# Splitting the up weights on ScalarE instead of by casting loads, in an attention and mixture-of-experts layer

**Profile.** The page is one execution under the profiler, slowest core; times in us unless marked ns, Lnnn a source line. Parts: engine busy times, 40 slices in busy tenths (PEclk is TensorE's granted clock), DMA queues, the critical chain, the costliest instruction groups (busy, mean ns, idle before and its releaser), DMA issues.

```text
span 95.8 us, 1059 instructions; the slowest of 8 cores (92.9 to 95.8 us)
## 1 busy us (share of the span) xinstructions
PE 82.1 (86%) x323; PEld 58.4 (61%) x323; DVE 57.4 (60%) x135; ACT 42.6 (44%) x61; POOL 33.3 (35%) x51
## 2 busy tenths in 40 slices
PE   6997868950789999999999999999999777777990
PEld 2335647720467997988888885665587444444860
DVE  5206422003722518896990990767889999999651
ACT  3310032200639005746999988957799800000000
POOL 6002600086664400002999508595222222220000
PEclk9999555579555555599999999999999999999999
DMA  0889999999993000000298004164956555664003
GB/s 15 160 258 272 271 303 287 302 370 323 295 261 114 0 0 3 0 0 0 29 330 298 7 3 176 43 219 157 322 181 219 219 219 221 243 241 171 0 0 110
DMA packets 5477, 15.91 MB, mean 166 GB/s; under 512 B 864, under 2 KB 1376, under 8 KB 5472
## 3 DMA queue, kind: packets, MB, share of 16 engines
q0 software_dynamic: 2880, 10.09, 31.7%
q1 hardware_dynamic: 2304, 5.29, 18.4%
q10 hardware_dynamic: 288, 0.46, 1.8%
HBM read 9.29 MB, written 0.26 MB: 100 GB/s over the span
## 4 chain that ended last, share of the span: by engine, by line
PE 50%; DMA 16%; DVE 16%; issue 7%; POOL 5%; ACT 3%; SPq 0%; DVEq 0%; POOLq 0%; ACTq 0%
PE banks L848 10%; DMA up_hi<-in_up 10%; PE banks L854 9%; PE banks L849 9%; DVE g_lo L630 8%; DMA x_s<-in_x_tok 6%; PE banks L880 5%; PE banks L822 4%; DVE own L623 3%; PE banks L871 2%; PE banks L892 2%; PE banks L900 2%; POOL up_lo L325 1%; PE banks L811 1%; POOL up_hi L383 1%
## 5 line engine op out<-in xcount | busy, mean ns | idle before, releaser
L325 POOL TENSOR_TENSOR up_lo<-up_raw,up_hi 128x512 fp32r<-128x512 f32 (+1 forms) x7 | 9.9, 1434 | 21.9 <-DVE vw L709 11.8
L848 PE MATMUL banks<-x_hi,up_hi 128*128 128x512 f32 x34 | 16.4, 482 | 0.6 <-ACT x_hi L471 0.6
L623 DVE TENSOR_TENSOR own<-own,banks 128x1024 f32<-128x1024 f32 x11 | 13.1, 1214 | 5.0 <-ACT own L491 5.0
L487 ACT ACTIVATE own<-banks 128x1024 f32<-128x1024 f32 x13 | 13.1, 1037 | 6.2 <-PE banks L854 6.1
L849 PE MATMUL banks<-x_hi,up_lo 128*128 128x512 f32 x34 | 14.3, 422 | 0.0
L854 PE MATMUL banks<-x_lo,up_hi 128*128 128x512 f32 x34 | 14.3, 427 | 0.0
L491 ACT ACTIVATE own<-own 128x1024 f32<-128x1024 f32 x13 | 13.5, 1062 | 0.0
L892 PE MATMUL banks<-g_lo,dn_hi 128*128 128x512 f32 x24 | 8.3, 426 | 3.6 <-DVE g_lo L630 3.6
L630 DVE TENSOR_TENSOR g_lo<-own,g_hi 128x1024 fp32r<-128x1024 f32 x8 | 9.9, 1250 | 0.0
L888 PE MATMUL banks<-g_hi,dn_hi 128*128 128x512 f32 x24 | 9.9, 412 | 0.0
L889 PE MATMUL banks<-g_hi,dn_lo 128*128 128x512 f32 x24 | 9.5, 397 | 0.0
(11 more groups left out here) (152 smaller groups left out, 122.0 us busy)
## 6 DMA issues: line engine op xcount, KB each, us to landing
g_hi<-own POOLq DMA_DIRECT2D x8, 512.0 KB, 2.9
dn_raw<-in_dn SPq DMA_DIRECT2D x4, 512.0 KB, 14.4
g_hi<-up_raw POOLq DMA_DIRECT2D x4, 512.0 KB, 2.9
dn_hi<-in_dn POOLq DMA_DIRECT2D x3, 512.0 KB, 5.1
up_raw<-in_up SPq DMA_DIRECT2D x2, 512.0 KB, 7.9
up_hi<-in_up POOLq DMA_DIRECT2D x2, 512.0 KB, 6.8
up_raw<-in_up SPq DMA_DIRECT2D x1, 640.0 KB, 10.0
up_hi<-in_up POOLq DMA_DIRECT2D x1, 640.0 KB, 6.8
```

The source lines that it names most:

```text
L325: eng.tensor_tensor(up_lo[:, UP_PIECES[p], :], up_raw[:, UP_PIECES[p], :], up_hi[:, UP_PIECES[p], :].bitcast(F32), ALU.subtract).then_inc( ...
L487: act.activation(act_t[j], h_ps[SLOT_OF[j]], ACT.Relu).then_inc(s_relu, 1)
L623: dve.tensor_tensor(act_t[j], act_t[j], weight.unsqueeze(1).to_broadcast([P, PAIR, NTOK]), ALU.mult).then_inc(s_g[j], PAIR)
L848: pe.matmul(h, up_hi[:, i, :], x_hi[:], start=True, stop=False)
```

**Starting point.**

| | before |
|---|---|
| time, median of 3 | 97.15 us |
| profiled execution, span of the slowest core (core 0) | 95.8 us |
| spans of the 8 cores | 92.9 to 95.8 us |
| busy: TensorE / VectorE / ScalarE / GpSimd | 82.1 / 57.4 / 42.6 / 33.3 us |
| chain that ended last, DMA up_hi | 10% of the span |

**Task.**

```python
# x: (64, 64, 128); one head of width 8, tiled 16 times; 64 experts, 8 of them used per token
q = layernorm(x) @ Wq + bq;  k = ctx @ Wk + bk;  v = ctx @ Wv + bv
s = (q @ k.T) / sqrt(128)
s = (s - mean(s)) / (std(s, ddof=1) + 1e-8) + where(mask, -1e-32, 0)
x = x + tanh(g_xattn) * (tile(softmax(s) @ v, 16) @ Wout + bout)

f = layernorm(x)
scores = sigmoid(f @ router_w.T)
# groups of 8 experts: the 4 groups with the largest sum of their top two (scores + bias),
# then the top 8 experts in them; weights = 2.5 * scores / sum of the chosen scores
routed = sum over experts e of combine[:, e] * (relu(f @ up_w[e]) ** 2 @ down_w[e])
shared = relu(f @ shared_up_w) ** 2 @ shared_down_w
out = x + tanh(g_ffn) * (routed + shared)
```

**Patch.** The high parts of the up weights are no longer loaded: ScalarE copies them from the plain weights into fp32r, piece by piece, at fixed places of its program. The plain weights are requested at once behind the small inputs, and the load of the packed parameters moves from SyncE's queue to ScalarE's. GpSimd computes sigma ahead of all low parts, and its later low parts wait for the first gated product instead of the combine weights. The routed weights are transposed behind pair 6, not 9. Of TensorE's warm-up products, the seven after the first eight are gone.

```diff
-ROUTED_WEIGHTS = 9
+ROUTED_WEIGHTS = 6
-WARM = [8, 6, 1, 0, 0]
+WARM = [8, 0, 0, 0, 0]
+UP_HI_AFTER = {1: 5, 2: 6, 3: 7}
...
@@ up_low
             for c in within(UP_PIECES[p], UP_CHUNKS):
                 eng.wait_ge(l_up[c], 16)
-                eng.wait_ge(l_uphi[c], 16)
+            eng.wait_ge(s_uphi[p], 1)
...
@@ block.sync
-            for dst, src, s in ((pa_s, pa, l_pa), (x_s, x_tok, l_x), (xT, xT_in, l_xT), (mask_u8, mask, l_mask)):
+            for dst, src, s in ((x_s, x_tok, l_x), (xT, xT_in, l_xT), (mask_u8, mask, l_mask)):
                 sp.dma_start(dst[:], src).then_inc(s, 16)
-            sp.wait_ge(l_ctx, 16)
...
@@ block.gpsimd
-            def up_high(c):
-
-                pool.dma_start(up_hi[:, UP_CHUNKS[c], :], up[:, UP_CHUNKS[c], :]).then_inc(l_uphi[c], 16)
-
-            pool.wait_ge(l_ctx, 16)
-            up_high(0)
-            up_high(1)
-            up_low(pool, 0)
-            up_high(2)
-            up_high(3)
-
             pool.wait_ge(s_var, 1)
             pool.tensor_tensor(sigma[:], var_s[:], pos_half[:], ALU.pow).then_inc(s_sigma, 1)
 
             pool.wait_ge(s_rz, 1)
-            up_high(4)
-            for p in range(1, UP_LO_EARLY):
+            for p in range(UP_LO_EARLY):
                 up_low(pool, p)
...
-            pool.wait_ge(s_comb, NT)
+            pool.wait_ge(s_g[0], PAIR)
             up_low(pool, UP_LO_EARLY + 1)
...
@@ block.scalar
-            for dst, src, s in ((ctxT, ctxT_in, l_ctx), (pb_s, pb, l_pb)):
+            for dst, src, s in ((pa_s, pa, l_pa), (ctxT, ctxT_in, l_ctx), (pb_s, pb, l_pb)):
                 act.dma_start(dst[:], src).then_inc(s, 16)
...
+            def up_high(p):
+
+                for c in within(UP_PIECES[p], UP_CHUNKS):
+                    act.wait_ge(l_up[c], 16)
+                act.copy(up_hi[:, UP_PIECES[p], :], up_raw[:, UP_PIECES[p], :]).then_inc(s_uphi[p], 1)
...
             act.copy(qT[:], qT_ps).then_inc(s_qT, 1)
+            up_high(0)
...
             values(0)
+            up_high(1)
+            up_high(2)
...
                 act.copy(pT[0:SEQ, i, 0, :], pT_ps[i][0:SEQ]).then_inc(s_pT0, 1)
 
+            up_high(3)
...
             act.preload_act_table_set("sigmoid_and_others")
+            up_high(4)
...
                 relu(j)
+                if j in UP_HI_AFTER:
+                    up_high(UP_HI_AFTER[j])
```

More of the change, by code:

```diff
@@ L282, in build @@
         s_ctxv, s_kcb = sem("s_ctxv"), sem("s_kcb")
-        l_uphi = [sem(f"l_uphi{c}") for c in range(len(UP_CHUNKS))]
+        s_uphi = [sem(f"s_uphi{p}") for p in range(len(UP_PIECES))]
         s_uplo = [sem(f"s_uplo{p}") for p in range(len(UP_PIECES))]
```

**Outcome.** Run time went down by 5.9%.

The changed kernel takes 91.34 us (median of 4 runs, 91.08 to 91.49) against 96.97 us for the kernel before in the same comparison: ratio 0.941, 95% interval 0.935 to 0.947. The forecast was 91.5 us.

A forecast was written before the change was run, and what follows sets the result against it. The prediction took VectorE to bound the last third, its unbroken run starting with the sixth pair's square. Sum: 97.15 - 3.9 (sigma) - 1.0 (clock) + 0.5 (copies) - 1.2 (contention) = 91.5 us, 8 in 10 between 88.7 and 94.3.

The forecast's parts named there:

- The wait for sigma: Ahead of the dense stage: sigma at about 14.8 us, exponentials at 19.8 instead of 23.7 us, 3.9 us off.
- The clock: TensorE's gap from 20.46 to 24.32 us closes, so its clock may rise earlier: 1 us off, missing warm-up products set against it.
- The warm-up products: TensorE's early chain: their absence stands against the earlier clock, within its 1 us, and returns in the strongest slower case.
- The copies' cost: ScalarE's copies between relus, some 2 us, fit mostly into its waits for TensorE: 0.5 us taken back.
- Less contention on GpSimd: Later low parts on GpSimd are less contended: 1.2 us off.
- the argument that I used for the routed weights: Routed weights three pairs earlier only move gating that then waits for the sixth pair's square on ScalarE; no size given.
- The other side: TensorE at half clock early and 3 us longer in dense stage, copies delaying 2.5 us: about 98.5 us; slower chance 0.04.

**Why the prediction was right, and which terms were not.**

**The outcome and its cause.** The change made the kernel 5.6 us faster, from 96.97 to 91.34 us, because sigma, a 1 us GpSimd instruction that the softmax waits for, no longer stands behind a low part that waits for a casting load from HBM. The kernel before with this one instruction moved ahead, and nothing else, took 90.55 us. The changed kernel with sigma alone made late again took 97.86 us. All other parts of the change together gain nothing beside it. One of them, the removal of the warm-up products, does harm; with these put back the changed kernel took 89.51 us, so the rest gains about 1 us. A wait of that size stands in the kernel before with only sigma moved: ScalarE's relu of pair 10, which overwrites the plain up weights, waits there 1.13 to 1.32 us on all eight cores for GpSimd's last low part, and in the changed kernel on none. Which of the other parts removed it no run separates.

The point to which all of this is carried is the sixth pair's square on ScalarE. VectorE works from it to the end almost without a break, and what comes behind it takes 36.5 to 36.6 us on the slowest core of every kernel here.

**The wait for sigma: right in kind, too large in its direct part.** I had forecast sigma at 14.8 us and the exponentials at 19.8 instead of 23.7 us, which was to be 3.9 us. Sigma ran at 14.88 us, the exponentials at 20.58, 3.14 us earlier. The missing 0.8 us is the early chain, the work up to the scores' variance: I took its last step to come when it came before, at 13.59 us, and it came at 14.63. That ScalarE and TensorE would then set the start, and no longer sigma, was right: VectorE began the softmax inputs at 17.63 us.

**The clock: right in direction, mis-sized.** I counted 1 us for a clock that rises earlier without the gap in TensorE's work. The step from exponentials to the first dense product shrank from 5.13 to 3.60 us, that from there to the scaled logits from 6.46 to 5.16 us, 2.8 us in all. With sigma made late in the changed kernel both were back at 5.12 and 6.46 us. In that run TensorE had been busy 1.45 of the 5 us before 25 us and then ran at a granted clock of 0.50, the lower level of 1.2 GHz, until 40 us. Its eight attention products took 2.05 us and not 1.13. A part of the first step, which no run separates, is that TensorE's second centring product, 1.22 us, then stands ahead of the transposes.

**The warm-up products: named only as a risk, a cost in fact.** I netted the removal of seven of TensorE's warm-up products into that 1 us. Put back, they brought the kernel to 89.51 us, against 91.1 to 91.3 us without them, 1.6 to 1.8 us. Without them the eight key products took 1.87 us and not 1.06, the eight query products 1.85 and not 1.04, and all that follows came later (slowest cores; two of the eight cores had 1.06 us without them too). That TensorE idles for 2.3 us ahead of the key products without them, at no cost by a busy share, is what misleads. On the page "TensorE: Matmul & The Clock Gate" (Part 1, What's actually happening) the Trainium skill says that a slow clock is TensorE's default and that activity releases it; these two runs agree, with 1.87 and 1.06 us for the same eight products.

**The copies' cost: 0.5 us forecast, about that measured, but in another place.** I expected ScalarE's copies of the up weights to hold up the relus. Instead they cost ahead of the dense stage: from the variance to the first dense product it took 9.55 us with the two copies in front of the exponentials, and 9.08 us with none, in the kernel before with only sigma moved. From there to the sixth square it took 28.59 us with copies and 29.30 us in that other kernel, whose relu of pair 10 had the wait for the last low part told above. So no cost of the copies shows there; the two kernels differ in other parts too, and the copies alone were not tried.

**Less contention on GpSimd, 1.2 us: this step failed.** I counted 1.2 us for later low parts that are less contended. The last three took 1.30 and 3.59 us before and 1.29 and 3.14 us after, but ScalarE's relu that waits for them waited in neither kernel. VectorE did get faster beside them: the shared experts' gated product, in two halves, took 4.79 us before and 1.29 us after. The halves, before and after (shortest, median and longest in ns):

```profile
L621 DVE TENSOR_TENSOR own<-own,ctxT x2: 1271/2432/3593, 45.5 to 46.7; 128x512 f32<-128x512 f32 x2
...
L622 DVE TENSOR_TENSOR own<-own,ctxT x2: 684/689/694, 39.5 to 40.1; 128x512 f32<-128x512 f32 x2
```

On the page "SBUF — State Buffer" (Who interferes with whom) the Trainium skill says that a VectorE instruction with two SBUF inputs contends with a GpSimd instruction that reads SBUF. Both inputs of this one lie in SBUF, and the trace agrees for the first half, 1.27 us beside a low part and 0.69 us with GpSimd idle. The second half, 3.59 us, began at 46.7 us, while GpSimd issued loads; its next low part began only at 47.80, when this half would have been over at 0.69 us. So the low parts alone do not explain it, and no run shows what held it.

Nothing of this reached the end, because VectorE then waits 3.85 us for the sixth square. From that square to the end it is 36.56 us before and 36.53 us after, and 36.54 to 36.55 us in the kernel before with only sigma moved and in the changed kernel with sigma late or with the warm-up products back. I should have put the gain at zero, by the argument that I used for the routed weights, that work made earlier only waits for this square. For those it held: behind pair 9 again the kernel took 91.28 us. Low parts count only where the relu waits for them, as it does, for 1.3 us, once sigma alone is moved.

**The sum.** Forecast: -3.9 - 1.0 + 0.5 - 1.2 = -5.6 us. On the slowest cores of the two profiles: +1.04 us until the variance, -4.18 us from there to the exponentials, -1.53 us from there to the dense stage, -1.30 us to the logits, -0.50 us to the sixth square, together -6.47 us, and 95.8 - 89.3 = 6.5 us. That the sum came so close to 5.6 us is luck: the clock term was 1.8 us too small, while the direct wait was 0.8 us and the contention term 1.2 us too large. The profiles' 6.5 us is also 0.9 us more than the 5.6 us between the medians.

**The other side.** The 98.5 us that I gave as the strongest way to a slower kernel had the right two ingredients, cold TensorE and held-up exponentials, but they cost 1.6 to 1.8 and 0.5 us, not enough to outweigh sigma. And TensorE's clock came back earlier in the dense stage, not 3 us later: it was at 1.00 again by 35 us, against about 41 us in the kernel before.

**What to carry to other kernels.**

Look for small instructions on which a whole stage waits, and what stands ahead of them in their engine's program: a queue in order turns any wait for a transfer into a wait of all behind it. Measure one-line reorderings alone before rebuilding the data flow around them; here the one line gave as much as the whole change, one of the parts that came with it cost 1.6 us, and the others gave about 1 us. Find the point behind which the timeline only shifts, here the sixth square with 36.5 us behind it, and count only what moves that point.

**What the runs showed that I had not expected.**

The granted clock in the profile did not show the cold TensorE. The changed kernel's slowest core has a granted clock of 1.00 in every stretch up to 25 us, yet its key products took 361 ns each, against 256 ns with the warm-up products, also at 1.00. Its context products show the same: a weight load of 337 ns in the median, exactly what the kernel before shows at a granted clock of 0.50. These are the views of one line, the changed kernel first:

```profile
L753 PE MATMUL banks<-pa_s,ctxT x8: 361/361/380, 7.1 to 8.7; 128*128 128x8 f32 x8
...
L805 PEld LDWEIGHTS banks<-m,ctxT_v x8: 286/337/337, 16.9 to 19.7; 128*128 128x128 f32 x8
```

and the kernel before:

```profile
L752 PE MATMUL banks<-pa_s,ctxT x8: 256/256/277, 7.1 to 7.9; 128*128 128x8 f32 x8
...
L804 PEld LDWEIGHTS banks<-m,ctxT_v x8: 286/337/337, 15.9 to 18.6; 128*128 128x128 f32 x8
```

The columns behind the count are the shortest, median and longest in ns. The Trainium skill says on the page "TensorE: Matmul & The Clock Gate" (Part 1, Seeing it yourself) that the clock's trace events have been seen to be unreliable on trn2; the trace agrees, with 361 and 256 ns at the same granted clock of 1.00. The duration of a known product is the better witness. The mean granted clock misleads in the same way: the slowest core of the changed kernel has 0.962, its core 3 only 0.920, yet core 3 needs only 85.2 us. Its key products took 1.06 us, not 1.87, and began 1.1 us earlier.
